# Graph attention layer: an earlier adjacency load and a reordered first stage

### What does this kernel compute?

```python
h = jnp.maximum(_layernorm(x, axis=-1), 0.0)
s_src = jnp.einsum('bnh,h->bn', h, attn_w_src)
s_dst = jnp.einsum('bnh,h->bn', h, attn_w_dst)
scores = s_src[:, :, None] + s_dst[:, None, :] + attn_b[0]
scores = leaky_relu(scores, negative_slope=0.2)
scores = jnp.where(adj + eye == 0, -jnp.inf, scores)
attn = softmax(scores, axis=-1)
out = x + jnp.einsum('bij,bjh->bih', attn, h)
```

### Which lines change?

In the first stage:

- The four adjacency loads of block 0 are issued behind the scalars of pairs 3, 4, 5 and 6, not behind those of 5, 6 and 7.
- On DVE the dots, masks, additions and searches are interleaved; ACT opens pairs 4, 5 and 6, DVE the others (before: ACT 0 and 1).
- PE makes four low parts of h (tiles 12 to 15), not six, with two accumulators in turn; three of them stand ahead of the turn of the best row and one behind the spread gate. DVE makes the low part of pair 5, in the main loop.
- Row w_src comes by a broadcasting DMA, not by a PE product and an ACT copy.
- PE waits for five searches as before, but then has three repeats of `keep_clock` ahead of the turn, not eight; the 14 repeats behind the gate become 10.
- The high parts of h of pairs 4 and 5 are made in the main loop.

In later blocks the s row is spread ahead of step 9 (before: 9, 8, 8), and the gate ahead of steps 13, 12 and 12 (before: 13, 11, 11).

```diff
@@ -44,9 +44,10 @@
     TURNED = [0, 1, 2, 3, 5, 7, 9]
     SUMMED = [t for t in range(T) if t not in TURNED]
     S_SUMMED = [t for t in SUMMED if t >= W]
-    ACT_OPENS_0 = 2
-    PE_LO = [10, 11, 12, 13, 14, 15]
-    DVE_LO = [0, 1, 2, 3, 4]
+    ACT_OPENS_0 = [4, 5, 6]
+    DVE_OPENS_0 = [0, 1, 2, 3, 7]
+    PE_LO = [12, 13, 14, 15]
+    DVE_LO = [0, 1, 2, 3, 4, 5]
 
     x_tiles = x.rearrange("(t p) h -> p t h", p=P)
     out_tiles = out.rearrange("(t p) h -> p t h", p=P)
@@ -63,14 +64,15 @@
         for g, at in enumerate((4, 7, 9, 10)):
             MASK_AT[b, g] = K * (b - 2) + at
     SUM_S_AT = {1: (0, 1), 2: (K, K + 1, K + 2), 3: (2 * K, 2 * K + 1, 2 * K + 2, 2 * K + 2)}
-    H_HI_ORDER = [5, 6, 7, 0, 1, 2, 3, 4]
-    H_LO_AT = {0: 2, 1: 3, 2: 4}
+    H_HI_ORDER = [6, 7, 0, 1, 2, 3, 4, 5]
+    H_LO_AT = {0: 2, 1: 3, 2: 4, 3: 5}
+    H_HI_AT = {0: 4, 1: 5}
     S_AT = 3
     FOLD_AT = 4
     GATES_AT = 5
-    SPREAD_S_AT = {1: 9, 2: 8, 3: 8}
+    SPREAD_S_AT = {1: 9, 2: 9, 3: 9}
     TURN_AT = {1: 11, 2: 10, 3: 10}
-    SPREAD_GATE_AT = {1: 13, 2: 11, 3: 11}
+    SPREAD_GATE_AT = {1: 13, 2: 12, 3: 12}
 
     with ExitStack() as ctx:
         def sb(name, shape, dt):
@@ -118,7 +120,7 @@
 
         gated = sb("gated", [P, 2, 2, C], F16)
         score = sb("score", [P, 2, 2, C], F32)
-        w_row = score[0:1, 0, :, :]
+        w_dst_row = score[0:1, 0, 0, :]
         ones_row = score[0:1, 1, 0, 0:P]
         bias_row = score[0:1, 1, 1, 0:1]
         prob = sb("prob", [P, 2, 2, C], F32)
@@ -142,6 +144,7 @@
         columns_loaded = sem("columns_loaded")
         rows_loaded = sem("rows_loaded")
         rows_spread = sem("rows_spread")
+        w_src_loaded = sem("w_src_loaded")
         spread_taken = sem("spread_taken")
         x_loaded = [sem(f"x_loaded{k}") for k in range(K)]
         adj_loaded = [[sem(f"adj_loaded{b}_{g}") for g in range(G)] for b in range(Q)]
@@ -210,13 +213,13 @@
 
         def opened_by(b, k):
 
-            return opened_by_act if b > 0 or k < ACT_OPENS_0 else opened_by_dve
+            return opened_by_act if b > 0 or k in ACT_OPENS_0 else opened_by_dve
 
         def opens_through(b, k):
 
             if b == 0:
-                return 2 * (k + 1) if k < ACT_OPENS_0 else 2 * (k + 1 - ACT_OPENS_0)
-            return 2 * (ACT_OPENS_0 + K * (b - 1) + k + 1)
+                return 2 * ((ACT_OPENS_0 if k in ACT_OPENS_0 else DVE_OPENS_0).index(k) + 1)
+            return 2 * (len(ACT_OPENS_0) + K * (b - 1) + k + 1)
 
         def search_number(b, k):
 
@@ -284,6 +287,8 @@
             for k in range(K):
                 tiles = slice(2 * k, 2 * (k + 1))
                 sp.dma_start(x_sb[:, tiles, :], x_tiles[:, tiles, :]).then_inc(x_loaded[k], 16)
+            sp.wait_ge(adj_loaded[0][G - 1], 16)
+            sp.dma_start(w_src_b[:, :], w_src.rearrange("(a h) -> a h", a=1).partition_broadcast(P)).then_inc(w_src_loaded, 16)
             for n in range(T):
                 sp.wait_ge(rest_added, n // W + 1)
                 sp.wait_ge(main_added, n + 1)
@@ -330,9 +335,8 @@
             pool.wait_ge(consts_ready, CONSTS)
             for k in range(K):
                 norm_scalars(k)
-                if k >= K - G + 1:
-                    load_adj(0, k - (K - G + 1))
-            load_adj(0, G - 1)
+                if 3 <= k < 3 + G:
+                    load_adj(0, k - 3)
             for b in range(1, Q):
                 for g in range(G):
                     load_adj(b, g)
@@ -354,7 +358,7 @@
             def low_part_of_h(m):
 
                 act.wait_ge(h_lo_summed, m + 1)
-                nc.scalar.activation(h_lo[:, PE_LO[m], 0:H], acc[1 + m % 4][:, 0:H], ACT.Copy).then_inc(h_lo_by_act, 1)
+                nc.scalar.activation(h_lo[:, PE_LO[m], 0:H], acc[BANKS - 2 + m % 2][:, 0:H], ACT.Copy).then_inc(h_lo_by_act, 1)
 
             def open_pair(b, k):
 
@@ -419,8 +423,7 @@
                 nc.scalar.activation(prob_hi[:, q % RING, :, :], prob[:, q % 2, :, :], ACT.Copy,
                                      scale=P_SCALE).then_inc(prob_hi_ready, 2)
 
-            act.dma_start(w_row[:, 0, :], w_dst.rearrange("(a h) -> a h", a=1)).then_inc(rows_loaded, 16)
-            act.dma_start(w_row[:, 1, :], w_src.rearrange("(a h) -> a h", a=1)).then_inc(rows_loaded, 16)
+            act.dma_start(w_dst_row, w_dst.rearrange("(a h) -> a h", a=1)).then_inc(rows_loaded, 16)
             act.dma_start(bias_row, attn_b.rearrange("(a h) -> a h", a=1)).then_inc(rows_loaded, 16)
             act.dma_start(w_sb[:, :, :], w_cols).then_inc(columns_loaded, 16)
             act.wait_ge(consts_ready, 1)
@@ -438,22 +441,18 @@
                     take_turned((3, 5, 7, 9, 11, 13, 15).index(t))
                 if t in (5, 7, 9, 11, 13, 15):
                     take_dots((5, 7, 9, 11, 13, 15).index(t))
-            high_part_of_h(5)
+            high_part_of_h(6)
             take_dots(len(TURNED) - 1)
-            open_pair(0, 0)
-            high_part_of_h(6)
-            open_pair(0, 1)
             high_part_of_h(7)
             high_part_of_h(0)
-            for m in range(2):
-                low_part_of_h(m)
-            act.wait_ge(rows_spread, 2)
-            nc.scalar.activation(w_src_b[:, :], acc[BANKS - 1][:, 0:H], ACT.Copy).then_inc(spread_taken, 1)
             take_s_row(0)
-            for m in range(2, len(PE_LO)):
-                low_part_of_h(m)
+            open_pair(0, 4)
+            open_pair(0, 5)
+            low_part_of_h(0)
+            open_pair(0, 6)
+            low_part_of_h(1)
             high_part_of_h(1)
-            high_part_of_h(2)
+            low_part_of_h(2)
             take_gate_row(0)
             for u in range(2):
                 exponentials(u)
@@ -461,8 +460,9 @@
             exponentials(2)
             exponentials(3)
             high_halves(1)
+            high_part_of_h(2)
             high_part_of_h(3)
-            high_part_of_h(4)
+            low_part_of_h(3)
 
             for q in range(PAIRS):
                 b, k = q // K, q % K
@@ -470,6 +470,8 @@
                     exponentials(2 * (q + AHEAD))
                     exponentials(2 * (q + AHEAD) + 1)
                     high_halves(q + AHEAD)
+                if q in H_HI_AT:
+                    high_part_of_h(H_HI_AT[q])
                 for found, at in SEARCH_AT.items():
                     if at == q + 1:
                         open_pair(*found)
@@ -498,7 +500,7 @@
                 if n == 0:
                     dve.wait_ge(spread_taken, 1)
                 if (t, column) == (S_SUMMED[0], 1):
-                    dve.wait_ge(spread_taken, 3)
+                    dve.wait_ge(w_src_loaded, 16)
                 dve.wait_ge(h_full_ready, t + 1)
                 if n >= 2:
                     dve.wait_ge(summed_ready, n - 1)
@@ -654,26 +655,30 @@
 
             for k in range(K):
                 norm_stats(k)
-            for t in SUMMED[:6]:
-                sum_dot(t, 0)
+            sum_dot(4, 0)
+            sum_dot(6, 0)
             make_masks(0, 0)
-            for t in SUMMED[6:]:
-                sum_dot(t, 0)
+            sum_dot(8, 0)
+            open_pair(0, 0)
+            sum_dot(10, 0)
+            sum_dot(11, 0)
+            open_pair(0, 1)
+            search(0, 1)
             make_masks(0, 1)
+            open_pair(0, 2)
+            search(0, 2)
             set_s_steep(0)
-            open_pair(0, 2)
+            sum_dot(12, 0)
             set_s_lo(0)
-            search(0, 1)
+            sum_dot(13, 0)
+            make_masks(0, 2)
             open_pair(0, 3)
-            search(0, 2)
             search(0, 3)
-            make_masks(0, 2)
-            open_pair(0, 4)
-            open_pair(0, 5)
+            sum_dot(14, 0)
+            sum_dot(15, 0)
+            make_masks(0, 3)
             search(0, 4)
             search(0, 5)
-            make_masks(0, 3)
-            open_pair(0, 6)
             open_pair(0, 7)
             search(0, 6)
             search(0, 7)
@@ -776,7 +781,6 @@
                 pe.wait_ge(prob_lo_ready, u + 1 if u < 2 else 2 * (q + 1))
                 if u == 0:
                     pe.wait_ge(ones_column_ready, 1)
-                    pe.wait_ge(h_lo_by_act, len(PE_LO))
                 if b == 0:
                     wait_h_lo(pe, j)
                 hi, lo = h_hi[:, j, :], h_lo[:, j, :]
@@ -850,29 +854,23 @@
                 if m == 0:
                     pe.wait_ge(minus_ident_ready, 1)
                     pe.wait_ge(turned_dots_ready, len(TURNED))
-                if m >= 4:
-                    pe.wait_ge(h_lo_by_act, m - 3)
-                nc.tensor.matmul(acc[1 + m % 4][:, 0:H], ident_f[:, :], h_full[:, t, :], start=True, stop=False)
-                nc.tensor.matmul(acc[1 + m % 4][:, 0:H], minus_ident[:, :], h_hi[:, t, 0:H], start=False,
+                if m >= 2:
+                    pe.wait_ge(h_lo_by_act, m - 1)
```

(29 more changed lines are left out.)

### What does the profiler show before the change?

One profiled execution on the slowest core, in us unless ns is written; L12 is line 12 of the kernel. 1 busy time (PEld: TensorE's weight loads), 2 busy tenths in 40 slices (PEclk: granted clock), 3 DMA queues, 4 the chain that ended last, 5 costly groups with the idle time before them and its releaser, 6 DMA issues.

```text
span 236.0 us, 4563 instructions; the slowest of 8 cores (231.9 to 236.0 us)
## 1 busy us (share of the span) xinstructions
PE 213.7 (91%) x1734; PEld 122.4 (52%) x1734; DVE 184.3 (78%) x328; ACT 143.5 (61%) x207; POOL 22.3 (9%) x57
## 2 busy tenths in 40 slices
PE   0679999977998899999989899999989999999993
PEld 0379933433444455555545455555545555555551
DVE  0798669399999995999999876999999199853005
ACT  2398894658877954957795790957956146543000
POOL 1478920000000000000000000000000000000000
PEclk9999999999999999999999999999999999999999
DMA  5883999999840513022000002020000022000004
GB/s 132 289 291 58 136 161 173 165 174 168 139 81 4 89 17 75 0 92 90 3 1 0 3 0 87 5 89 3 1 3 1 3 89 89 3 0 3 0 0 178
DMA packets 6955, 17.07 MB, mean 72 GB/s; under 512 B 788, under 2 KB 788, under 8 KB 6934
## 3 DMA queue, kind: packets, MB, share of 16 engines
q0 software_dynamic: 2304, 8.39, 21.8%
q1 hardware_dynamic: 4480, 8.39, 10.4%
q10 hardware_dynamic: 150, 0.01, 0.0%
HBM read 20.98 MB, written 4.19 MB: 107 GB/s over the span
## 4 chain that ended last, share of the span: by engine, by line
PE 47%; DVE 30%; issue 10%; ACT 6%; DMA 3%; DVEq 1%; POOL 1%; SPq 0%; ACTq 0%; POOLq 0%
PE acc L795 10%; PE acc L793 10%; PE acc L794 10%; DVE prob_lo L628 8%; DVE score L614 5%; PE acc L842 5%; DVE gated L600 4%; PE acc L855 4%; DVE best L546 3%; DMA x_sb<-in_x 3%; ACT open_d L366 2%; DVE x_sb L652 2%; DVE dot_junk L506 2%; PE acc L833 2%; ACT prob L404 1%
## 5 line engine op out<-in xcount | busy, mean ns | idle before, releaser
L793 PE MATMUL acc<-h_hi,prob_hi 128*128 128x460 f16 x256 | 91.3, 357 | 1.2 <-DVE prob_lo L621 1.2
L795 PE MATMUL acc<-h_hi,prob_lo 128*128 128x460 f16 x256 | 91.4, 357 | 0.0
L794 PE MATMUL acc<-h_lo,prob_hi 128*128 128x460 f16 x256 | 91.4, 357 | 0.0
L404 ACT ACTIVATE prob<-score,dots 128x512 f32<-128x512 f32 x64 | 44.0, 719 | 41.0 <-DVE score L614 40.7
L614 DVE SCALAR_TENSOR_TENSOR score<-s_row,d_steep,gated 128x512 f32<-128x512 f32 x64 | 45.3, 749 | 1.5 <-DVE gated L593 0.2
L628 DVE SCALAR_TENSOR_TENSOR prob_lo<-prob,prob_hi 128x1024 f16<-128x1024 f32 x31 | 37.8, 1220 | 7.2 <-ACT prob_hi L419 7.2
L419 ACT ACTIVATE prob_hi<-prob 128x1024 f16<-128x1024 f32 x31 | 32.8, 1057 | 13.2 <-PE acc L795 11.1
L795 PEld LDWEIGHTS acc<-h_hi,prob_lo 128*128 128x128 f16 x256 | 24.8, 97 | 24.9
L793 PEld LDWEIGHTS acc<-h_hi,prob_hi 128*128 128x128 f16 x256 | 24.7, 97 | 20.3 <-DVE prob_lo L621 1.7
L794 PEld LDWEIGHTS acc<-h_lo,prob_hi 128*128 128x128 f16 x256 | 24.8, 97 | 18.6
L806 PE MATMUL acc_rest<-h_hi,prob_hi 128*128 128x53 f16 x256 | 26.6, 186 | 4.1 <-DVE prob_lo L628 4.1
(11 more groups left out here) (72 smaller groups left out, 201.1 us busy)
## 6 DMA issues: line engine op xcount, KB each, us to landing
mask<-in_adj POOLq DMA_DIRECT2D x16, 512.0 KB, 12.7
x_sb<-in_x SPq DMA_DIRECT2D x8, 512.0 KB, 10.0
out<-x_sb SPq DMA_DIRECT2D x16, 256.0 KB, 2.1
score<-in_w_dst ACTq DMA_DIRECT2D x1, 2.0 KB
score<-in_w_src ACTq DMA_DIRECT2D x1, 2.0 KB
score<-in_b ACTq DMA_DIRECT2D x1, 0.0 KB
w_sb<-in_w ACTq DMA_DIRECT2D x1, 4.0 KB, 8.5
```

Of the source, the lines that this page charges most:

```text
L404: nc.scalar.activation(prob[:, q % 2, half, :], score[:, q % 2, half, :], ACT.Exp, bias=dots[:, j, 0:1]).then_inc(prob_ready, 1)
L793: nc.tensor.matmul(out_main, p_hi, hi[:, 0:MAIN], start=start, stop=False)
L794: nc.tensor.matmul(out_main, p_hi, lo[:, 0:MAIN], start=False, stop=False)
L795: last = nc.tensor.matmul(out_main, p_lo, hi[:, 0:MAIN], start=False, stop=stop)
```

### How fast was the old version?

| what | value |
|---|---|
| time, median of 3 runs | 239.26 us (237.54 to 241.25) |
| profiled execution, its own time | 238.12 us |
| its span (slowest core; all cores 231.9 to 236.0) | 236.0 us |
| PE busy | 213.7 us (91%) |
| DVE busy | 184.3 us (78%) |
| ACT busy | 143.5 us (61%) |
| first product of the main loop starts at | 52.02 us |
| adjacency load, issue to landing | 12.7 us median, 16 loads |

### Did it help?

New time over old: 0.966, so faster.

The changed kernel takes 230.31 us (median of 4 runs, 229.36 to 231.56) against 238.81 us before, a ratio of 0.966 with a 95% interval of 0.958 to 0.975: faster by 3.4%. One of the four runs before, at 241.25 us, was in a slower state of the chip and the ratio leaves it out, which makes the difference 8.0 us (238.4 to 230.4 us by the means) and not the 8.5 us of the medians. A ratio in this document is worked out over the runs and can differ by some tenths of a percent from the quotient of the medians beside it. The prediction was 235.1 us with a range of 232.0 to 238.6, so the direction was foreseen and the size was missed by half (4.2 us foreseen, 8.5 measured).

What follows compares the result with a forecast made beforehand. The prediction took the start to be bound by DVE's fold and PE's queue, meeting at the turn of the best row. Sum: 5.0 - 1.2 + 0.4 = about 4.2 us off 239.26, giving 235.1 us, range 232.0 to 238.6.

Steps and rivals of the forecast that it cites:

- The fold: First stage, DVE: earlier loads and interleaving give back most of 3.5 us idle time; fold near 38.5 us, not 42.56.
- the two named waits: DVE before the fold: 1.99 us for an adjacency load and 1.56 us for ACT's additions, both to be removed.
- this fear: First stage: GpSimd's scalars for the last pairs wait behind the load issues, which may delay the last dots by 1 us.
- The turn on PE: End of first stage: with a shorter queue PE is ready near 39 us; first product 4.5 to 5.5 us earlier.
- The loss in the first block: Behind the first product DVE sets the pace; one more low part there costs 1.22 us.
- The later positions: Later blocks: later gates may save a few tenths of PE's waiting, 0.4 us in the sum.
- The path to the other side: Early adjacency loads slow x and GpSimd scalars, last dots 3 us late, fuller first block eats the gain: about 240 us.

### Why was the prediction right in direction and too small?

The prediction was that the changed kernel would take 4.2 us off, to 235.1 us; it took off 8.5 us, to 230.3 us (ratio 0.966, interval 0.958 to 0.975).

**The main cause, measured.** The first stage ends 6.7 us earlier on the core that sets the time (first product at 45.3 us, not 52.0), and the main loop is 1.8 us shorter (182.2 us from first product to end, not 184.0). On that core the 6.7 us are two things of about equal size: the fold of the best row, the end of the search on DVE, comes 3.5 us earlier, and the turn on PE no longer lags 3.3 us behind it. On the mean of the eight cores the fold is the main one: 3.6 us of the fold, 0.6 us of the lag and 1.8 us of the main loop make up the 6.1 us by which the mean span fell in the two profiled executions (233.4 to 227.2 us).

**The fold: right in its size, and only in part by the waits that were named.** Said was that earlier adjacency loads with interleaved work would give back most of DVE's 3.5 us of idle time and bring the end of the fold from 42.6 to about 38.5 us. It ended at 39.1 us on the core of the page. But the two named waits, for a load (1.99 us) and for ACT's additions (1.56 us), fell only to 0.75 and 1.3 us. Another 1.3 us were waits for h that the interleaved order filled with other work, and 0.8 us was less work of DVE. With the loads issued late again the changed kernel's fold started at 41.4 us on the mean of the cores, where it has 38.5 and the kernel before 42.1; with the early loads alone the kernel before took 239.8 us, 1.0% longer (interval 0.2 to 1.8%), and its fold came 1.6 us later, since the last turned dots came 1.6 us later and DVE then waited 3.62 us (core 6) for ACT's additions behind them. So the early loads need the new order. The scalars on GpSimd did fall behind, as was feared: ACT waited 1.45 us and 0.49 us for them, and the last turned dots came at 30.4 us, before at 29.7 (0.5 us later on the mean of the cores); the chain of the changed kernel now runs through them. From the last dots it goes to ACT's high parts, its s row and its additions, and DVE waited for those 1.3 us in three pieces before the fold. So this fear was part of the truth, with at most some 0.7 us lost. (The row of w_src, now a DMA, shows up in no wait; neither it nor the high parts of h that moved into the main loop were tried alone.)

**The turn on PE: right in kind, undersized.** Said was that PE would be ready near 39 us and the first product 4.5 to 5.5 us earlier. PE was ready at 38.0 us and waited 1.16 us for the fold's end. But the sum went from the fold's old end to its new one, with something for the queue, while on the core that sets the time the queue's whole lag of 3.3 us is added to the fold's 3.5. The prediction had that wait, 3.64 us with the turn in it, in its rows, and did not add it in full. Its price of 2.1 us for a low part was also that of the lower clock level, as core 5 had it; on the six cores without a lag the last four of the six took about 1.1 us each. Start: 5.0 us foreseen, 6.7 measured. With about the old amount of PE work put ahead of the turn again the changed kernel took 235.3 us, 5.0 us more. In the kernel before, two low parts fewer ahead of the turn gave 236.3 us (ratio 0.992) with eight repeats of a product ahead of the turn to keep PE busy, and no sure gain with three (237.0 us, ratio 0.996, interval 0.992 to 1.001).

The lag is not the same in each core. PE makes the same f32 pair in 2.02 us at 1.2 GHz and in 1.02 us at 2.4 GHz, and before the change core 0 had risen by 32.9 us, core 5 only by 42.9 us. Six of eight cores had no lag. In 15 of the 24 executions of the kernel before that the experiments' ratios rest on, the longest core took 235.5 us or more (235.9 on the mean), with a mean over all cores and executions of 233.6; in four of the changed kernel the mean over cores is 227.7 us and that of the longest cores 228.6. So the change takes 6.0 us from the mean core and 7.3 us from the longest one; it removed a tail too, which is worth about 1.3 us by these means and 2.4 us in the execution of the page. The Trainium skill, page "TensorE: Matmul & The Clock Gate", section "What's actually happening", has the point of that rise vary by 500 ns either way; that it varies the traces bear out, but here it lies some 10 us apart between cores of one execution, and the measurement decides.

**The loss in the first block: right sign, half the size.** Said were 1.2 us for one more low part on DVE. The block took 0.6 us longer (48.03, before 47.46). Up to 25.9 us behind the first product the two blocks run alike, though DVE is full there in both (7.93 and 7.96 of 8 us). Then DVE makes the added low part, which takes 1.13 us of its time, and PE comes to its next s row 0.36 us later than before and loses another 0.14 us at the step behind it. From there to the block's end both are alike again to 0.1 us. So only about half of DVE's 1.13 us reached PE.

**The later positions: the step that failed.** Said were a few tenths of a microsecond of PE's waiting, 0.4 in the sum, for spreading the s row and the gates of the later blocks one step later. Blocks 1 and 2 became 2.5 us shorter. With the old positions put back the changed kernel took 232.55 us, 2.2 us more. Before, PE waited 1.1 and 0.8 us at two gates and 1.1 us at one s row, in blocks where it is otherwise hardly ever idle, so that nearly each wait is added to the end. All three are gone after; in their place PE waits 1.0 us for the best row in block 1, so that its idle time in blocks 1 and 2 went from 3.0 to 1.0 us. The other 0.5 us of the gain shows in no wait. No row of the prediction showed PE's waits behind 60 us, and those three lie behind 100 us.

**The sum again, by what was measured on the core of the page:** fold 3.5, lag 3.2 (3.3 before, less 0.1 after), first block -0.6, blocks 1 and 2 together 2.5 (1.3 and 1.2), end behind the last block -0.1: 8.5 us, as in the spans (236.0 to 227.5). The path to the other side, late dots and a fuller first block, was real in its parts (0.7 us on the last dots, 0.6 us in the block), but too small to matter.

### What carries over to other kernels?

Where the time is that of the slowest of several cores, read the wait on every core: a queue that is just short enough on six cores and 3.3 us too long on one lengthens the time by what that core lies behind the rest (here 2.0 us, 236.0 against 234.0 on the slowest core without a lag), and slack of about a microsecond ahead of a meeting point buys back the tail. An earlier load pays only where the consumer's order lets it use the data: with the old order it moved DVE's idle time from the load to ACT and cost 1%. And before giving small positions "a few tenths", list every wait of the engine that is busy to the end over the whole span: three waits of 1.1, 0.8 and 1.1 us were there to be read, though not the one of 1.0 us that took their place.

### What was not expected of the hardware?

- The rise of PE from 1.2 to 2.4 GHz in one execution of one program lies some 10 us apart between cores (first short product at 32.9 us on core 0, at 42.9 us on core 5), with PE busy without gaps from 30 us to the end of its queue in both. The granted clock is 1.00 on both sides of this rise; only the durations tell (2.02 and 1.02 us for the f32 pair).
- PE fell back within the first stage in the kernel before with two low parts moved behind the gate and three repeats of a product ahead of the turn, where it idled 2.71 us ahead of the turn: on six cores the next f32 pair took 2.02 us, and over the cores the first product came 0.8 to 1.6 us late. This fall, unlike the first rise, shows in the granted clock (0.50 from 44 to 48 us on core 4). It came behind shorter idle time too: with eight repeats on two cores, behind 1.64 us, and in the changed kernel with its loads issued late on one core, behind 1.49 us; there it showed only behind the turn. Idle time alone doesn't settle it, as four other cores of each of these two idled 1.5 to 1.6 us and did not fall. Five more repeats of a product of 0.22 us each came with 236.3 us in place of 237.0. The kernel before was 0.4 us faster too beside them (238.5 and 238.9 us) and the intervals of the two ratios overlap, so the size is not sure; but the first product then followed the turn after 6.2 us on six cores, and without them on none. Products whose result nobody reads can be worth their place.
- In the changed kernel's profiled execution core 5 was granted 0.79 of the clock from 52 to 60 us, and its first product to end took 182.0 us, no more than on the others (182.0 to 182.3): while DVE sets the pace of the first block, PE's clock costs nothing there.
